# A graph attention layer on one core: the feed-forward bias product in four pieces, and new orders for the opening and the closing

## The chip, the core and the metric

The kernel runs on one core of a Trainium2 chip. The core has a matrix engine (TensorE, PE in the profile), three engines for elementwise work (VectorE or DVE, ScalarE or ACT, GpSimd or POOL), and SyncE (SP), which here only issues DMA transfers. Each engine runs its own program in order; engines wait for each other through counters (semaphores). The metric is the time of one execution on the device in microseconds, lower is better.

## The reference

A layer on 4 x 1024 tokens of 256 numbers as it stands; the kernel's own inputs are 64 graphs of 128 tokens, each with a 128 x 128 adjacency of zeros and ones. Eight heads of 32, a feed-forward width of 1024.

```python
normed = _layernorm(hidden, g1, b1)
q, k, v = heads(normed @ Wq + bq), heads(normed @ Wk + bk), heads(normed @ Wv + bv)
logits = einsum('bhnd,bhmd->bhnm', q, k) / sqrt(Hd) + (2.0 * adj - 1.0)
weights = softmax(logits) * (0.25 + 0.75 * adj)
weights = weights / maximum(weights.sum(-1), 1e-06)
hidden = hidden + (weights @ v) @ Wo + bo
h2 = _layernorm(hidden, g2, b2)
return hidden + gelu(h2 @ Wf1 + bf1) @ Wf2 + bf2
```

## The kernel before

**Units and pieces.** The work is cut into 16 units of 4 graphs (512 tokens). Every large product is made of three half-precision products (high x high, high x low, low x high), so each operand exists as a high part, mostly written by ScalarE, and a low part, by VectorE or GpSimd. For a unit u the steps are: `load_x`, `load_adj`; statistics and `normalise`; `norm_T(0, u, part)`, DMA transposes of both parts (unit 0 by TensorE); four `qk_piece`, two `val_piece`, `adj_transposes`; for each pair of graphs (pr = 0, 1) `rough_logits`, a `maximum` on VectorE, `shift_transposes` (one product that turns the maxima), a copy by ScalarE, and `logits`, in which the shift is taken off; for each graph j `add_adjacency`, `exp_of`, `weighted`, `p_hi_part`, `p_lo_part` and `mix_values`, then the division; per pair `att_hi`, `att_lo`, `att_T` (DMA transposes), `project`, `residual`; the second normalisation with `norm_T(1, u, part)`; eight `ff1_piece`, each followed by `gelu`, `h_hi_part`, `h_lo_part`; two blocks of four `ff2_piece` quarters; `finish`, `store`. A piece on TensorE is some 12 wide matmuls into a 512-column accumulator bank, a mix 24 narrow ones and 8 of one column.

**Order.** Every engine has its order written out by hand: `opening()` for the first units, a loop of 6 iterations (units interleaved: attention of a later unit with the feed-forward of an earlier one) in `iteration(i)`, and `closing()` for the last units. In the profiled execution TensorE leaves the opening at about 191 us and enters the closing at about 420 us. Three banks `flex[0..2]` are handed from piece to piece; `logit` holds one pair's logits; `mixed` holds the mixes and, at the start, the bias products.

**Waits.** A wait such as `pe.wait_ge(logit_moved, 2)` holds all that stands behind it on its engine. On SyncE too: a transposing DMA stands in the queue behind the loads that were issued ahead of it.

**The bias product.** The second normalisation's shift b2 is folded into the bias of the feed-forward: bf1 + b2 @ Wf1. It is one column per 128 outputs, 8 columns of two halves, each a one-column product in full precision (`shift_times`, profile line L2016); VectorE adds the result to the bias in `fold_ff1_bias`, and it is first needed by the first `gelu`. `mix_values(0, 0)` waits for it, since both use the bank `mixed`.

In the profile L2028 is every product through `accumulate` (qk, val, project, ff1, mix), L2086 the rough logits, L2091 the shift's transposition, L2098 and L2106 the logits, L2055 and L2060 TensorE's transposes, L2146 the second feed-forward product.

Of the kernel before, what the change touches and what calls it, by code (L numbers as in the profile page):

```python
# [9 lines left out]
ACT = mybir.ActivationFunctionType  # L10
# [4 lines left out]
def gnn_layer(nc, x, adj, Wq, bq, Wk, bk, Wv, bv, Wo, bo, g1, b1, g2, b2, Wf1, bf1, Wf2, bf2, out):  # L15
# [6 lines left out]
    FC = FF // P  # L22
# [5 lines left out]
    WS = 16.0  # L28
# [18 lines left out]
    with ctx:  # L47
# [127 lines left out]
        def _(sp):  # L175
# [54 lines left out]
            def opening():  # L230
                sp.wait_ge(x_loaded, 16)
                sp.wait_ge(x_loaded, 32)
                sp.wait_ge(norm_lo_ready[0], 1)
                sp.nop(nofuse=True)
                sp.wait_ge(val, 2)
                sp.nop(nofuse=True)
# [3 lines left out]
                norm_T(0, 1, 0)  # L240
                load_x(3)
                sp.wait_ge(x_loaded, 64)
                load_x(4)
                load_adj(1)
                sp.wait_ge(norm_hi_ready[0], 4)
                sp.nop(nofuse=True)
                sp.wait_ge(val, 4)
                sp.nop(nofuse=True)
                norm_T(0, 2, 0)
                sp.wait_ge(att_T_hi, 1)  # L250
                sp.nop(nofuse=True)
                att_T(0, 0, 0)
                sp.wait_ge(norm_lo_ready[0], 2)
                sp.nop(nofuse=True)
                sp.wait_ge(norm_lo_pool[0], 2)
                sp.nop(nofuse=True)
                norm_T(0, 2, 1)
                sp.wait_ge(x_loaded, 80)
                load_x(5)
                sp.wait_ge(att_lo_pool, 1)  # L260
                sp.nop(nofuse=True)
                att_T(0, 0, 1)
                sp.wait_ge(att_T_hi, 2)
# [5 lines left out]
                load_adj(2)  # L269
                sp.wait_ge(norm_hi_ready[0], 6)  # L270
                sp.nop(nofuse=True)
                sp.wait_ge(val, 6)
# [5 lines left out]
                att_T(1, 0, 0)  # L278
                sp.wait_ge(att_lo_pool, 2)
                sp.nop(nofuse=True)  # L280
                att_T(1, 0, 1)
                load_adj(3)
# [6 lines left out]
                sp.wait_ge(out_ready, 1)  # L289
                store(0, 0)  # L290
                load_x(6)
# [12 lines left out]
                store(0, 1)  # L304
                sp.wait_ge(att_T_hi, 6)
                sp.nop(nofuse=True)
                att_T(2, 1, 0)
# [3 lines left out]
                sp.wait_ge(norm_lo_ready[0], 4)  # L311
                sp.nop(nofuse=True)
                sp.wait_ge(val, 8)
                sp.nop(nofuse=True)
                sp.wait_ge(norm_lo_pool[0], 4)
                sp.nop(nofuse=True)
                norm_T(0, 4, 1)
                load_x(7)
                load_adj(4)
                norm_T(0, 4, 0)  # L320
                sp.wait_ge(norm_hi_ready[1], 4)
                sp.nop(nofuse=True)
                norm_T(1, 2, 0)
                sp.wait_ge(norm_lo_ready[1], 4)
                sp.nop(nofuse=True)
                norm_T(1, 2, 1)
                sp.wait_ge(att_T_hi, 7)
                sp.nop(nofuse=True)
                att_T(3, 0, 0)
                store(1, 0)  # L330
                sp.wait_ge(att_lo_pool, 4)
                sp.nop(nofuse=True)
                att_T(3, 0, 1)
                store(1, 1)
                sp.wait_ge(adj_T, 5)
                load_adj(5)
# [3 lines left out]
                att_T(3, 1, 0)  # L340
                load_x(8)
# [3 lines left out]
                sp.wait_ge(norm_lo_pool[0], 5)  # L345
                sp.nop(nofuse=True)
# [52 lines left out]
            def closing():  # L399
                sp.wait_ge(norm_lo_ready[1], 20)  # L400
                sp.nop(nofuse=True)
                norm_T(1, 10, 1)
                norm_T(1, 10, 0)
# [3 lines left out]
                sp.wait_ge(adj_T, 13)  # L407
                load_adj(13)
                store(9, 1)
# [3 lines left out]
                att_T(11, 0, 1)  # L413
                sp.wait_ge(val, 26)
                sp.nop(nofuse=True)
                norm_T(0, 13, 0)
# [6 lines left out]
                norm_T(1, 11, 0)  # L423
                sp.wait_ge(norm_lo_ready[1], 22)
                sp.nop(nofuse=True)
                norm_T(1, 11, 1)
                sp.wait_ge(att_lo_pool, 13)
                sp.nop(nofuse=True)
                att_T(12, 0, 1)
                att_T(12, 0, 0)  # L430
                store(10, 0)
# [8 lines left out]
                sp.wait_ge(norm_lo_pool[0], 14)  # L440
                sp.nop(nofuse=True)
                norm_T(0, 14, 1)
                norm_T(0, 14, 0)
                load_adj(14)
# [3 lines left out]
                norm_T(1, 12, 0)  # L448
                store(10, 1)
# [7 lines left out]
                sp.wait_ge(att_T_hi, 28)  # L457
                sp.nop(nofuse=True)
                att_T(13, 1, 0)
                sp.wait_ge(att_lo_ready, 14)  # L460
                sp.nop(nofuse=True)
                att_T(13, 1, 1)
                sp.wait_ge(val, 30)
# [7 lines left out]
                load_adj(15)  # L471
# [8 lines left out]
                att_T(14, 0, 0)  # L480
                sp.wait_ge(att_lo_pool, 15)
                sp.nop(nofuse=True)
                att_T(14, 0, 1)
                store(11, 1)
                sp.wait_ge(att_T_hi, 30)
                sp.nop(nofuse=True)
                att_T(14, 1, 0)
# [3 lines left out]
                sp.wait_ge(norm_hi_ready[1], 28)  # L491
                sp.nop(nofuse=True)
                norm_T(1, 14, 0)
                sp.wait_ge(norm_lo_ready[1], 28)
                sp.nop(nofuse=True)
                norm_T(1, 14, 1)
                sp.wait_ge(att_T_hi, 31)
                sp.nop(nofuse=True)
                att_T(15, 0, 0)
                sp.wait_ge(att_lo_pool, 16)  # L500
# [4 lines left out]
                att_T(15, 1, 0)  # L505
                sp.wait_ge(att_lo_ready, 16)
                sp.nop(nofuse=True)
                att_T(15, 1, 1)
                store(12, 0)
                store(12, 1)  # L510
# [4 lines left out]
                sp.nop(nofuse=True)  # L515
                norm_T(1, 15, 1)
                store(13, 0)
                store(13, 1)
# [1494 lines left out]
        def _(pe):  # L2013
# [1979 lines left out]
```

## Time and profile before

| | us |
|---|---|
| runs | 667.16, 665.72, 665.37 (median 665.72) |
| the profiled execution's own time | 668.27 |
| its span in the profile | 666.5 |
| TensorE busy | 633.8 (95%) |
| VectorE, ScalarE, GpSimd busy | 498.1, 530.5, 516.8 |

Mean granted clock of TensorE 0.986 of full speed. A busy share is a mean over the opening, the loop and the closing, which differ: TensorE has no idle time in the loop, and nearly all of its 32.7 us of idle time lie before 80 us, in single gaps of the closing, and at the end. Times below are microseconds from the start of the span; on TensorE the length of a row is from a matmul's start to its modelled end, so that neighbouring rows overlap and the distance of two starts is what a piece takes.

### The profile page before, as it was taken

Reading aid. Unit: us, or ns where it says so; the run is one execution under the profiler, and the core shown is the slowest. Engines: PE = TensorE matmul, PEld = TensorE weight load, DVE = VectorE, ACT = ScalarE, POOL = GpSimd, SP = SyncE. Lnnn points to the kernel's source line nnn. Section 1 sums busy time; section 2 is a strip of 40 time slices with the busy share of each in tenths; the row PEclk is TensorE's granted clock in tenths of the full one; section 3 lists DMA queues with packets and bytes.
Section 4 is the critical chain, followed back from the end, with each engine's and each line's share of the span. In section 5 each row is a group of like instructions: output and inputs, shape, how many; then the busy total and the mean of one; then the engine's idle time right before and its main releaser. Section 6 shows DMA issues by size and latency. Waiting matters only on the chain.

```text
span 666.5 us, 19894 instructions
## 1 busy us (share of the span) xinstructions
PE 633.8 (95%) x8228; PEld 443.7 (67%) x8228; DVE 498.1 (75%) x878; ACT 530.5 (80%) x841; POOL 516.8 (78%) x424
## 2 busy tenths in 40 slices
PE   5887799999999999999999999899999999999997
PEld 4654467576767758576776858576676767668655
DVE  5888897687888878788878888678787767767310
ACT  5677789788898889889898888888896798778661
POOL 2476689979888797988879797785978966786943
PEclk9987899999999999999999999999999999999999
DMA  8515042233342432323243333336502324311230
GB/s 214 173 50 112 1 81 65 62 84 95 91 64 73 95 77 50 79 75 75 71 94 79 73 68 79 56 73 81 97 18 48 65 48 84 55 41 33 64 95 32
DMA packets 129340, 49.52 MB, mean 74 GB/s; under 512 B 102016, under 2 KB 129024, under 8 KB 129280
## 3 DMA queue, kind: packets, MB, share of 16 engines
q1 hardware_dynamic: 128464, 47.87, 33.6%
q8 instruction: 45, 0.74, 0.5%
q10 hardware_dynamic: 816, 0.79, 0.4%
q14 instruction: 15, 0.12, 0.1%
HBM read 16.13 MB, written 8.39 MB: 37 GB/s over the span
## 4 chain that ended last, share of the span: by engine, by line
PE 49%; POOL 23%; issue 11%; ACT 8%; DMA 4%; DVE 3%; SPq 2%; POOLq 0%; DVEq 0%; ACTq 0%
PE flex L2028 27%; PE flex L2146 12%; POOL h_lo L580 7%; POOL p_lo L568 5%; PE mixed L2028 3%; POOL rstd L549 3%; POOL v_lo L563 2%; POOL minus_mean L546 2%; ACT nrm L1002 2%; PE logit L2106 2%; DMA nT_lo<-n_lo 2%; POOL hid L558 1%; POOL var_eps L547 1%; DMA aT_lo<-a_lo 1%; PE mixed L2016 1%
## 5 line engine op out<-in xcount | busy, mean ns | idle before, releaser
L568 POOL TENSOR_TENSOR p_lo<-p,p_hi 128x1024 f16<-128x1024 f32 x64 | 139.0, 2173 | 68.4 <-ACT p_hi L1037 68.2
L580 POOL TENSOR_TENSOR h_lo<-h,h_hi 128x512 f16<-128x512 f32 x128 | 147.8, 1174 | 39.2 <-ACT h_hi L1047 35.4
L2146 PE MATMUL flex<-wf_hi,h_hi 128*128 128x256 f16 x512 | 139.7, 273 | 1.2 <-ACT h L1043 0.8
L2146 PE MATMUL flex<-wf_hi,h_lo 128*128 128x256 f16 x512 | 139.5, 273 | 0.0
L2146 PE MATMUL flex<-wf_lo,h_hi 128*128 128x256 f16 x512 | 139.5, 273 | 0.0
L1043 ACT ACTIVATE h<-flex,bias_folded 128x512 f32<-128x512 f32 x128 | 87.5, 686 | 38.1 <-PE flex L2028 30.7
L2028 PE MATMUL flex<-nT_hi,wf_hi 128*128 128x512 f16 x256 | 97.2, 380 | 4.0 <-DMA nT_lo<-n_lo 3.6
L2028 PE MATMUL flex<-nT_hi,wf_lo 128*128 128x512 f16 x256 | 97.0, 379 | 0.0
L2028 PE MATMUL flex<-nT_lo,wf_hi 128*128 128x512 f16 x256 | 97.0, 379 | 0.0
L3043 DVE TENSOR_TENSOR p<-e,weight 128x1024 f32<-128x1024 f32 x64 | 84.2, 1331 | 3.7 <-ACT e L1034 3.6
L3038 DVE TENSOR_TENSOR e<-logit,adjT 128x1024 f32<-128x1024 f32 x64 | 76.6, 1214 | 9.8 <-PE logit L2106 9.2
L1047 ACT ACTIVATE h_hi<-h 128x512 f16<-128x512 f32 x128 | 78.8, 626 | 2.2
L1002 ACT ACTIVATE nrm<-hid,offset,rstd 128x256 f32<-128x256 f32 (+1 forms) x128 | 68.8, 589 | 14.6 <-POOL offset L552 14.5
L1037 ACT ACTIVATE p_hi<-p 128x1024 f16<-128x1024 f32 x64 | 67.2, 1050 | 14.6 <-DVE p L3043 12.2
L3033 DVE TENSOR_REDUCE shift<-logit 128x16 bf16<-128x2048 f32 x32 | 73.1, 2284 | 4.3 <-PE logit L2086 4.2
L1034 ACT ACTIVATE e<-e 128x1024 f32<-128x1024 f32 x64 | 65.4, 1046 | 3.4 <-DVE e L3038 3.3
L2146 PEld LDWEIGHTS flex<-wf_hi,h_hi 128*128 128x128 f16 x512 | 50.0, 98 | 10.4 <-ACT h L1043 1.3
L2146 PEld LDWEIGHTS flex<-wf_lo,h_hi 128*128 128x128 f16 x512 | 50.1, 98 | 6.2
L2146 PEld LDWEIGHTS flex<-wf_hi,h_lo 128*128 128x128 f16 x512 | 50.1, 98 | 5.8
L3006 DVE BATCH_NORM_STATS2 bn<-hid 128x6 f32<-128x256 f32 (+1 forms) x128 | 46.9, 412 | 5.0 <-DMA hid<-in_x 4.7
L3016 DVE TENSOR_TENSOR n_lo<-nrm,n_hi 128x512 f16<-128x512 f32 x45 | 42.6, 953 | 8.6 <-ACT n_hi L1008 8.0
L3073 DVE SCALAR_TENSOR_TENSOR hid<-flex,hid 128x512 f32<-128x512 f32 (+1 forms) x32 | 22.0, 688 | 35.2 <-PE flex L2146 34.5
(123 smaller groups left out, 1619.9 us busy)
## 6 DMA issues: line engine op xcount, KB each, us to landing
hid<-in_x SPq DMA_DIRECT2D x16, 512.0 KB, 4.0
out<-hid SPq DMA_DIRECT2D x32, 256.0 KB, 2.3
adj_sb<-in_adj SPq DMA_DIRECT2D x16, 256.0 KB, 3.0
h_hi<-in_L_gnn_Wf SPq DMA_DIRECT2D x1, 1024.0 KB, 8.9
h_lo<-in_L_gnn_Wf SPq DMA_DIRECT2D x1, 1024.0 KB, 11.2
aT_hi<-a_hi SPq DMA_TRANSPOSE x32, 2.4
aT_lo<-a_lo SPq DMA_TRANSPOSE x32, 2.4
nT_lo<-n_lo SPq DMA_TRANSPOSE x30, 3.1
```

The lines of the kernel that those rows point to most:

```text
L568: pool.tensor_tensor(p_lo[s][:, :], p32[s][:, :], p_hi[s][:, :], ALU.subtract).then_inc(p_lo_ready, 1)
L580: pool.tensor_tensor(h_lo[:, f, :], h32[:, f % 4, :], h_hi[:, f, :], ALU.subtract).then_inc(h_lo_pool, 1)
L1002: ins = act.activation(nrm[k][:, j, :], hid[:, bass.ds(u * U + j, 1), :].rearrange("p a n -> p (a n)"), ACT.Identity, bias=offset[k][:, j: ...
L1034: act.activation(e32[j][:, :], e32[j][:, :], ACT.Exp, scale=EXP_SCALE).then_inc(exp_ready, 1)
L1037: act.activation(p_hi[j % 2][:, :], p32[j % 2][:, :], ACT.Copy).then_inc(p_hi_ready, 1)
L1043: act.activation(h32[:, f % 4, :], of[:, :], ACT.Gelu, bias=bias_folded[:, 4 + f:5 + f], scale=1.0 / WS).then_inc(gelu_done, 1)
L1047: act.activation(h_hi[:, f, :], h32[:, f % 4, :], ACT.Copy).then_inc(h_hi_ready, 1)
L2028: mm = pe.matmul(dst, lhs, rhs, start=(n == 0), stop=(n == len(pairs) - 1))
L2146: mm = pe.matmul(dst[:, jj * D:(jj + 1) * D], lhs, rhs, start=(f == 0 and n == 0), stop=(f == FC - 1 and n == 2))
L3033: dve.tensor_reduce(shift[:, :].rearrange("p (r x) -> p r x", x=HD)[:, :, 0:2 * DC], logit[:, :].rearrange("p (r s q) -> p r s q", r=HC, q ...
L3038: dve.tensor_tensor(e32[j][:, :].rearrange("p (r c q) -> p r c q", r=HC, c=DC), logit_of(j % 2), adjT[:, j, :].unsqueeze(1).unsqueeze(1).t ...
L3043: dve.tensor_tensor(p32[j % 2][:, :].rearrange("p (h q) -> p h q", q=P), e32[j][:, :].rearrange("p (h q) -> p h q", q=P), weight[:, j, :]. ...
```

## The change

The bias product becomes a function of a part: two columns (8 matmuls) each. Part 0, with the two waits, stands between qk_piece(0, 3) and rough_logits(0, 0); parts 1 to 3 stand after logits(0, 0) and adj_transposes(1). The orders of `opening()` and `closing()` are new on all five engines, with the banks and the waits that go with them; the functions called are otherwise the same and are called as often. In the loop only two waits of TensorE on the two halves of one transposed block change places. The core of the diff:

```diff
-            def shift_in_ff1_bias():
-                pe.wait_ge(small_loaded, 80)
-                pe.wait_ge(w_loaded[4], 16)
-                for f in range(FC):
+            def shift_in_ff1_bias(part):
+                if part == 0:
+                    pe.wait_ge(small_loaded, 80)
+                    pe.wait_ge(w_loaded[4], 16)
+                for f in (2 * part, 2 * part + 1):
                     mm = shift_times(mixed[:, f:f + 1], raw_f1, 3, chunk(f))
-                mm.then_inc(f1_bias_made, 1)
+                if part == 3:
+                    mm.then_inc(f1_bias_made, 1)
...
+                shift_in_ff1_bias(0)
                 pe.wait_ge(qk_hi, 4)
                 rough_logits(0, 0)
+                pe.wait_ge(qk_lo, 3)
+                val_piece(0, 0, flex[1])
                 pe.wait_ge(qk_lo, 4)
-                val_piece(0, 0, flex[2])
+                val_piece(0, 1, flex[2])
                 pe.wait_ge(shift_ready, 1)
                 shift_transposes(0, 0)
-                val_piece(0, 1, flex[1])
                 pe.wait_ge(shift_rows_ready, 1)
                 logits(0, 0)
-                shift_in_ff1_bias()
+                pe.wait_ge(val_sum, 1)
+                pe.wait_ge(adj_loaded, 32)
+                adj_transposes(1, flex[1])
+                shift_in_ff1_bias(1)
+                shift_in_ff1_bias(2)
+                shift_in_ff1_bias(3)
                 pe.wait_ge(logit_moved, 2)
                 rough_logits(0, 1)
```

The other moves that are spoken of below, as orders without their waits:

```
TensorE, opening
  before  rough_logits(1,1)  qk_piece(2,0)  shift_transposes(1,1)  logits(1,1)  project(0,0)  project(0,1)
  after   rough_logits(1,1)  project(0,0)  qk_piece(2,0)  shift_transposes(1,1)  logits(1,1)  project(0,1)
  before  qk_piece(2,3)  norm_transposes(1,0,0)  mix_values(1,1)  norm_transposes(1,0,1)  rough_logits(2,0)
  after   qk_piece(2,3)  rough_logits(2,0)  mix_values(1,1)  norm_transposes(1,0,0)  adj_transposes(2)  norm_transposes(1,0,1)
  before  ff2_piece(0,1,3)  val_piece(3,0)  mix_values(2,2)  ff1_piece(1,0)  ff1_piece(1,1)
  after   shift_transposes(3,0)  ff2_piece(0,1,0)  ff2_piece(0,1,1)  logits(3,0)  ff2_piece(0,1,2)  ff2_piece(0,1,3)
          ff1_piece(1,0)  ff1_piece(1,1)  mix_values(2,2)
TensorE, closing
  before  qk_piece(11,3)  ff1_piece(9,0)  mix_values(10,2)
  after   qk_piece(11,3)  mix_values(10,2)  ff1_piece(9,0)
  before  rough_logits(14,1)  ff2_piece(12,0,0)  project(13,0)  shift_transposes(14,1)
  after   rough_logits(14,1)  ff1_piece(12,7)  project(13,0)  val_piece(14,0)  shift_transposes(14,1)
  before  ff2_piece(12,1,3)  qk_piece(15,3)  ff1_piece(13,0)  mix_values(14,2)
  after   qk_piece(15,3)  ff2_piece(12,1,2)  ff2_piece(12,1,3)  mix_values(14,2)  ff1_piece(13,0)
SyncE, opening
  before  norm_T(0,1)  load_x(3)  load_x(4)  load_adj(1)  norm_T(0,2,0)  att_T(0,0,0)  norm_T(0,2,1)  load_x(5)
          att_T(0,0,1)  att_T(0,1)  load_adj(2)  norm_T(0,3,0)
  after   load_adj(1)  load_x(3)  load_x(4)  norm_T(0,1)  load_x(5)  norm_T(0,2,0)  load_x(6)  load_adj(2)
          att_T(0,0,0)  att_T(0,0,1)  norm_T(0,2,1)  att_T(0,1)  load_adj(3)
  before  att_T(2,1)  norm_T(0,4,1)  load_x(7)  load_adj(4)  norm_T(0,4,0)
  after   load_x(7)  att_T(1,1)  load_adj(4)  norm_T(1,1)  att_T(2,0)  att_T(2,1)  norm_T(0,4,0)  norm_T(0,4,1)
```

Near the end, ff2_piece(15,0,0) waits for 127 gelu pieces and 124 low halves in place of 128 gelu pieces; project(15,0) goes ahead of ff1_piece(14,6).

## Rows read from the trace of the kernel before

**Rows 1.** Page, section 1: busy time, share of the span, number of instructions.
```profile
PE 633.8 (95%) x8228; PEld 443.7 (67%) x8228; DVE 498.1 (75%) x878; ACT 530.5 (80%) x841; POOL 516.8 (78%) x424
```

**Rows 2.** Windows: stretch, length, busy of each engine, PEclk, DMA share, GB/s.
```profile
40.00:50.00 10.00, 8.26 (x119) 5.01 (x117) 10.00 (x16) 10.00 (x15) 7.43 (x8) 1.00 0.01 3
50.00:60.00 10.00, 5.92 (x139) 3.39 (x139) 7.45 (x14) 8.17 (x13) 6.31 (x4) 0.71 0.74 145
...
240.00:400.00 160.00, 160.00 (x2173) 112.21 (x2171) 132.72 (x231) 138.27 (x220) 140.46 (x112) 1.00 0.33 76
...
650.00:666.50 16.50, 11.98 (x102) 9.53 (x100) 1.38 (x2) 2.48 (x4) 5.76 (x4) 0.96 0.10 33
```

**Rows 3.** Windows, finer, around the low clock.
```profile
27.00:30.00 3.00, 3.00 (x80) 2.90 (x69) 2.75 (x4) 0.87 (x1) 1.00 (x1) 1.00 0.58 112
...
31.00:37.00 6.00, 6.00 (x39) 4.00 (x40) 5.57 (x9) 3.41 (x5) 4.21 (x2) 0.50 0.66 186
...
55.00:61.00 6.00, 4.29 (x67) 2.18 (x63) 3.48 (x4) 3.81 (x7) 1.31 (x2) 0.50 0.75 157
```

**Rows 4.** Timeline of PE, 27 to 75: start, length, line, [idle before <-what ended it].
```profile
27.75 4.66 PE L2016 MATMUL mixed<-ln_cols,h_hi 128*128 128x1 f32 x32
32.34 0.61 PE L2086 MATMUL logit<-kT,qT 32*128 32x128 f16 x16
...
37.58 0.22 PE L2091 MATMUL logit<-ident_bf,shift 128*128 128x128 bf16 x1
...
39.17 0.19 PE L2028 MATMUL mixed<-v_hi,p_hi 128*128 128x33 f16 x1
...
39.98 0.38 PE L2028 MATMUL flex<-nT_hi,wq_hi 128*128 128x512 f16 x1
...
41.27 0.38 PE L2028 MATMUL flex<-nT_hi,wk_hi 128*128 128x512 f16 x1
...
56.53 0.59 PE L2028 MATMUL flex<-nT_hi,wq_hi 128*128 128x512 f16 x1 [1.34 <-DMA nT_lo<-n_lo]
...
74.33 0.41 PE L2055 MATMUL flex<-ident,nrm 128*128 128x128 f32 x2 [3.14 <-ACT nrm L1002]
```

**Rows 5.** Timeline of DVE, the second maximum and the later a_lo.
```profile
33.01 2.29 DVE L3033 TENSOR_REDUCE shift<-logit 128x16 bf16<-128x2048 f32 x1 [0.43 <-PE logit L2086]
...
59.90 0.69 DVE L3061 TENSOR_TENSOR a_lo<-att,a_hi 128x512 f16<-128x512 f32 x1 [2.36 <-DMA aT_lo<-a_lo]
```

**Rows 6.** Page, section 6: DMA issues, KB each, median us to landing.
```profile
h_hi<-in_L_gnn_Wf SPq DMA_DIRECT2D x1, 1024.0 KB, 8.9
...
aT_lo<-a_lo SPq DMA_TRANSPOSE x32, 2.4
```

**Rows 7.** Timeline of SP's DMA issues.
```profile
11.24 0.51 SPq L201 DMA_DIRECT2D h_hi<-in_L_gnn_Wf  x1
...
54.59 0.57 SPq L177 DMA_DIRECT2D hid<-in_x  x1
55.27 1.19 SPq L191 DMA_TRANSPOSE aT_lo<-a_lo  x1
...
143.88 7.23 SPq L186 DMA_TRANSPOSE nT_hi<-n_hi  x2
...
419.16 2.88 SPq L186 DMA_TRANSPOSE nT_hi<-n_hi  x1
```

**Rows 8.** Timeline of PE, the single stalls after 100.
```profile
118.60 0.18 PE L2028 MATMUL mixed<-v_hi,p_hi 128*128 128x33 f16 x1 [0.86 <-POOL v_lo L563]
...
148.72 0.38 PE L2028 MATMUL flex<-nT_hi,wq_hi 128*128 128x512 f16 x1 [0.89 <-issue]
...
425.40 0.38 PE L2028 MATMUL flex<-nT_hi,wf_hi 128*128 128x512 f16 x1 [1.86 <-DMA nT_lo<-n_lo]
...
561.75 0.23 PE L2091 MATMUL logit<-ident_bf,shift 128*128 128x128 bf16 x1 [0.79 <-DVE shift L3033]
...
581.00 0.38 PE L2028 MATMUL flex<-nT_hi,wf_hi 128*128 128x512 f16 x1 [0.64 <-DMA nT_lo<-n_lo]
```

More of the change, by code:

```diff
@@ L1136, in opening @@
                 att_hi(0, 1)
+                exp_of(1, 1)
+                act.wait_ge(offset_ready[0], 4)
+                normalise(0, 3, 0)
+                act.wait_ge(normed[0], 7)
+                act.wait_ge(nT_ready[0][0], 32)
+                norm_hi(0, 3, 0)
                 val_hi_part(1, 1)
@@ L1226, in opening @@
                 table_of(ACT.Exp)
+                act.wait_ge(qk, 15)
+                qk_hi_part(3, 2, flex[0])
+                act.wait_ge(logit_moved, 11)
+                exp_of(2, 2)
+                normalise(0, 4, 0)
                 act.wait_ge(gelu_done, 8)
@@ L2208, in opening @@
                 mix_values(0, 2)
+                pe.wait_ge(shift_ready, 3)
+                shift_transposes(1, 0)
                 pe.wait_ge(qk_lo, 8)
@@ L2216, in opening @@
                 rough_logits(1, 1)
+                pe.wait_ge(aT_ready[0], 16)
+                pe.wait_ge(aT_ready[1], 16)
+                project(0, 0, flex[2])
                 pe.wait_ge(nT_ready[0][0], 32)
                 pe.wait_ge(nT_ready[0][1], 32)
-                qk_piece(2, 0, flex[0])
+                qk_piece(2, 0, flex[1])
                 pe.wait_ge(shift_ready, 4)
@@ L2369, in opening @@
                 ff2_piece(1, 1, 1, flex[1])
+                pe.wait_ge(val_sum, 8)
+                pe.wait_ge(nT_ready[0][1], 64)
+                pe.wait_ge(nT_ready[0][0], 64)
+                qk_piece(4, 0, flex[0])
                 pe.wait_ge(p_lo_ready, 13)
@@ L2534, in closing @@
                 qk_piece(11, 3, flex[0])
+                pe.wait_ge(att_ready, 42)
+                pe.wait_ge(val_lo, 22)
+                mix_values(10, 2)
                 pe.wait_ge(qk_lo, 46)
@@ L2742, in closing @@
                 mix_values(13, 0)
+                pe.wait_ge(qk_lo, 57)
+                qk_piece(14, 3, flex[0])
                 pe.wait_ge(qk_lo, 58)
@@ L2816, in closing @@
                 mix_values(14, 1)
+                pe.wait_ge(qk_lo, 62)
+                qk_piece(15, 3, flex[0])
                 ff2_piece(12, 1, 2, flex[2])
                 ff2_piece(12, 1, 3, flex[2])
-                pe.wait_ge(qk_lo, 63)
-                qk_piece(15, 3, flex[1])
+                pe.wait_ge(att_ready, 58)
+                pe.wait_ge(p_lo_ready, 59)
+                mix_values(14, 2)
                 pe.wait_ge(nT_ready[1][0], 208)
                 pe.wait_ge(nT_ready[1][1], 208)
-                ff1_piece(13, 0, flex[0])
@@ L2835, in closing @@
+                ff1_piece(13, 2, flex[0])
+                pe.wait_ge(gelu_done, 106)
+                pe.wait_ge(adj_loaded, 256)
+                adj_transposes(15, flex[2])
+                pe.wait_ge(shift_ready, 31)
+                shift_transposes(15, 0)
+                ff1_piece(13, 3, flex[1])
+                pe.wait_ge(att_ready, 59)
                 pe.wait_ge(p_lo_ready, 60)
                 mix_values(14, 3)
-                pe.wait_ge(shift_ready, 31)
-                shift_transposes(15, 0)
@@ L2857, in closing @@
                 rough_logits(15, 1)
-                pe.wait_ge(resid_done, 29)
-                ff1_piece(13, 7, flex[1])
-                pe.wait_ge(gelu_done, 111)
+                pe.wait_ge(weight_ready, 16)
+                ff1_piece(13, 7, flex[2])
+                pe.wait_ge(gelu_done, 110)
+                project(14, 0, flex[1])
+                pe.wait_ge(gelu_done, 112)
                 pe.wait_ge(aT_ready[1], 480)
@@ L3803, in closing @@
                 attended(13, 3)
+                dve.wait_ge(rough_done, 30)
+                maximum(14, 1)
                 dve.wait_ge(att_T_hi, 28)
@@ L3879, in closing @@
                 att_lo(14, 1)
+                dve.wait_ge(logit_done, 31)
+                add_adjacency(15, 0)
+                add_adjacency(15, 1)
+                dve.wait_ge(rough_done, 32)
+                maximum(15, 1)
                 dve.wait_ge(proj_done, 29)
```

1961 lines of the change are left out of this document (952 added, 1009 removed).

## The prediction

> **What bounds the kernel now.** I read the page first: TensorE is busy 633.8 of 666.5 us, so 32.7 us of idle TensorE is everything that another order can win, unless it changes the clock [rows 1]. No operation is added or taken away, so only the idle time and the clock count. Next the windows, to see where the idle time lies. The loop has none: 160.00 busy of 160.00 from 240 to 400. In the opening TensorE is busy 5.92 of 10 us between 50 and 60, and between 40 and 50 VectorE and ScalarE are both busy 10.00 of 10, so there they set the pace. The end, 650 to 666.5, has 11.98 busy of 16.5 [rows 2]. Finer windows show the clock: at 1.00 (2.4 GHz) with TensorE 3.00 of 3.00 busy from 27 to 30, then at 0.50 (1.2 GHz) from 31 to 37 and again from 55 to 61 [rows 3]. Last come the timelines of TensorE, VectorE and SyncE's queue, in which a bracket gives the idle time ahead of an instruction and what ended it [rows 4, 5, 7, 8].
>
> The reader should see three kinds of idle time: a start that waits for the first loads and that no order here touches, a chain of short stalls up to 75 us in which VectorE, ScalarE and transposing DMAs feed TensorE by turns, and single stalls later, in an otherwise full TensorE, each with one late producer.
>
> **The split product.** It is now one row of 32 one-column products, 4.66 us from 27.75 [rows 4]; the four pieces are the same 32 products, 8 in each, so 4.66 / 4 = 1.17 us apiece. Piece 0 goes ahead of the first rough logits. It waits for a weight load that is issued at 11.24 and lands 8.9 later, near 20.1 [rows 6, 7]; TensorE gets there at about 21.5 (27.75 less some 6 us of value pieces, rough products, logits and waits that now come behind), so I put the wait at nothing; if the adjacency load that SyncE now issues early slows that landing, up to 1 us is lost, with the first rough logits queued behind it. Three pieces stay between the first logits and rough_logits(0,1), so that these come 1.17 us earlier in this place. Only the folded bias reads the product, and the first feed-forward piece comes some 45 us later: finishing it in a later piece costs nothing.
>
> **Opening up to 75 us.** From 32.34 rough_logits(0,1) moves to about 31.2. The gain doesn't run through: shift_transposes(0,1) at 37.58 comes after two other pieces, and then comes the stretch where VectorE and ScalarE are full [rows 2, 4]. I take nothing for it; bounds are 0 and 1.2. Near 55, project(0,0) is put ahead of shift_transposes(1,1), beside qk_piece(2,0), which filled that place alone at half clock and began after 1.34 us of waiting for a transposed block [rows 4]. I let the two cancel, useful work against a later shift. The long stall of 3.14 us before norm_transposes(1,0,0) hangs on normalise, after GpSimd's square root of the first residuals, and keeps its length. But rough_logits(2,0) and mix_values(1,1) now run ahead of it. A mix takes 39.98 - 39.17 = 0.81, a rough product some 0.3 (half of its 0.61 at half clock): 1.1 [rows 4]. The stall starts about 0.35 later by my walk through the new order, which leaves **0.75** (bounds 0 and 1.1).
>
> **Single stalls behind it** [rows 8]. A piece of TensorE work takes 41.27 - 39.98 = 1.29 us [rows 4].
> - mix_values(2,2) waited 0.86 for GpSimd's low part of the values. Now four quarters and two feed-forward pieces stand ahead of it after the shift: **0.86** (bounds 0 and 0.86).
> - qk_piece(4,0) at 148.72 waited 0.89. Its high transpose was issued at 143.88, behind a load of x and one of the adjacency [rows 7]. Both loads are now issued far earlier: **0.89**.
> - ff1_piece(9,0) waited 1.86 behind a transpose whose issue took 2.88 on SyncE at 419.16 [rows 7]. The block doesn't land earlier; mix_values(10,2), 0.81, goes ahead as it does in the loop: **0.81**.
> - shift_transposes(14,1) waited 0.79 for the maximum, behind two pieces; three stand there now, 1.29 more: **0.79**.
> - ff1_piece(13,0) waited 0.64; a mix and more are put ahead: **0.64**.
> The loop itself keeps its order but for two waits on the same transposes that change places: nothing, as no work stands between them. The end keeps its order apart from project(15,0). The first last quarter waits for less, but the next one still waits for the last low half: nothing (bounds 0 and 0.8).
>
> The sum is 0.75 + 0.86 + 0.89 + 0.81 + 0.79 + 0.64 = 4.74 us. A stall that is filled by moving work leaves a gap where the work came from. I can't price these one by one; bounds are nothing and the whole 4.74. I deduct a quarter, 1.2, since most moves go into stretches where TensorE is at 160.00 of 160.00 and the work has several microseconds to spare. That leaves 3.5. The profiled execution's own time is 668.27 (its span and 1.8 around it), so 664.8 by it; the median of the runs, 665.72, lies 2.55 below, which makes **662.2 us**.
>
> **The clock, weighed.** From 31 to 37 TensorE ran at half clock although it had been busy all the time from 27 to 30, most of it with the one-column products; these 6.0 us at 0.50 are 3.0 us of work at 1.00 [rows 3, 4]. What of it could be won is less: the maximum that shift_transposes(0,1) needs ends at 33.01 + 2.29 = 35.30, so 37.58 - 35.30 = 2.3 at most [rows 4, 5]. If the one-column row brings the clock down, cutting it to 3.5 us with wide work around it may keep the clock up. I put 0 into the sum, because three quarters of the row stand together still, straight after narrow logits.
> The Trainium skill, "TensorE: Matmul & The Clock Gate", section "What's actually happening", says that the clock is throttled unless TensorE was busy lately. The row doesn't agree at face value, since a full TensorE was throttled; by the page's rule alone the split changes nothing in the clock and the sum stays, by the row it could give those 2.3.
>
> **Rivals.**
> *The forecast*, 662.2, chance 0.48; own range 660.4 to 664.2: no deduction and 0.6 more from the bounds of the opening, or a deduction of 2.4 and 0.8 lost at the weight load.
> *It comes back* (0.25): the opening ends level, since VectorE and ScalarE at 10.00 of 10 hand the delay on, and the stalls at 118 and 148 reappear at other producers. Only 0.81 + 0.79 + 0.64 = 2.24 remain, less 1.2: 664.7. For it speaks that an idle engine moves around in such chains; against it that after 80 us TensorE has slack nearly everywhere.
> *SyncE's queue gets in the way* (0.15), which is slower. The loads of x(6) and of adjacency 2, 512 and 256 KB, now go ahead of the first attention transposes. Before, aT_lo issued at 55.27 behind one load of 512 KB at 54.59 freed its reader at 59.90, 4.6 later, against 2.4 as the median [rows 5 to 7]: 2.2 for 512 KB, 3.3 for 768. TensorE's project(0,0) waits for it, and behind that now stand qk_piece(2,0) and shift_transposes(1,1); at half clock the added piece is 2.6. Together 5.9, and if the idle time brings another low stretch like 55 to 61 (4.29 busy, so 2.1 lost [rows 3]) 8.0. 665.72 - 3.5 + 5.9 = 668.1, with the clock 670.2; I take 669. It decides once shift_transposes(1,1) starts later than about 63. Against it: the loads are issued as soon as their buffers are free, perhaps 10 us ahead, and would have landed.
> *The clock stays up* (0.12): 662.2 - 2.3 = 659.9, by the row above.
>
> **How the numbers follow.** 0.3%, 2.0 us, is about what a measurement of this kernel can tell from no change: faster is below 663.7, slower above 667.7. The forecast gives 0.44 faster and 0.04 same; "comes back" 0.03, 0.20 and 0.02 slower; the queue 0.03 same and 0.12 slower; the clock 0.10 and 0.02 same. Faster 0.57, same 0.29, slower 0.14. The range reaches from the clock's case with no deduction and the 1.2 of rough_logits(0,1), 657.5, to the lower price of the queue's case with a little more, 668.5; I leave out its low-clock end.
>
> **What would show it.** Right: no idle time before mix_values(2,2), qk_piece(4,0), shift_transposes(14,1) and ff1_piece(13,0); about 1 us before ff1_piece(9,0); loop iterations of 38.1 us; TensorE idle some 29 us in all. Wrong: shift_transposes(1,1) later than before, aT_lo landing more than 5 us after its issue, a clock of 0.50 in a place where it was 1.00, or rather no 0.50 at 31 to 37; new stalls of over 1 us after 80.

## The result

The changed kernel took 662.0 us in the median of 12 runs (659.29 to 664.19), the kernel before, run beside it, 667.56 (664.8 to 671.45). The ratio is 0.9914, interval 0.989 to 0.9937: faster by 5.7 us (4.2 to 7.3). In a second measurement, listed below with the experiments, it was 0.9937 (0.9912 to 0.9962), 4.2 us. The prediction, 662.2 us in 657.5 to 668.5, holds the time; it had worked with a change of 3.5 us.

The page of the changed kernel, section 1, answers to [rows 1]:

```profile
PE 629.9 (95%) x8228; PEld 443.0 (67%) x8228; DVE 501.4 (76%) x878; ACT 531.9 (80%) x841; POOL 514.6 (78%) x424
```

TensorE's idle time went from 32.7 to 660.9 - 629.9 = 31.0 us, only 1.7 less, and its busy time fell by 3.9 for the same 8228 matmuls. The second cannot be work that has gone. Of it, 3.2 lie in the opening: there TensorE was busy for 15.0 us at half clock before 80 us, and is for 9.3 now, which is worth 2.9. The closing has 0.7, at a clock of 1.00. The windows show the stages (stretch, length, busy PE, PEld, DVE, ACT, POOL, PEclk, DMA share, GB/s), to be read against [rows 2, 3]:

```profile
40.00:50.00 10.00, 7.86 (x183) 5.25 (x182) 10.00 (x20) 8.39 (x14) 5.71 (x5) 1.00 0.20 34
50.00:60.00 10.00, 4.94 (x59) 3.16 (x56) 8.02 (x11) 5.92 (x9) 4.93 (x7) 0.66 1.02 154
240.00:400.00 160.00, 160.00 (x2143) 111.44 (x2139) 133.75 (x234) 138.38 (x219) 139.44 (x110) 1.00 0.34 78
650.00:660.90 10.90, 7.63 (x70) 6.60 (x68) 1.38 (x2) 0.00 (x0) 0.54 (x1) 0.95 0.15 50
```

```profile
27.00:30.00 3.00, 3.00 (x57) 2.90 (x44) 3.00 (x4) 2.30 (x4) 2.67 (x3) 1.00 0.87 239
31.00:37.00 6.00, 4.70 (x43) 2.54 (x47) 5.45 (x9) 4.18 (x7) 4.28 (x3) 0.72 0.32 99
55.00:61.00 6.00, 4.43 (x39) 2.67 (x43) 3.80 (x5) 4.32 (x8) 0.09 (x1) 0.67 0.50 102
```

The loop is full as before. From 50 to 60 TensorE is busy even less, 4.94 in place of 5.92. From 31 to 37 the mean clock is 0.72 in place of 0.50: the first stretch at 1.2 GHz lasts 3.4 us here, 6.8 in the profile of before. The timeline of TensorE in the opening, beside [rows 4] (start, length, line, in brackets the idle time before and what ended it):

```profile
27.84 0.28 PE L2021 MATMUL mixed<-ln_cols,h_hi 128*128 128x1 f32 x2
...
30.51 0.29 PE L2093 MATMUL logit<-kT,qT 32*128 32x128 f16 x8
...
36.07 0.22 PE L2098 MATMUL logit<-ident_bf,shift 128*128 128x128 bf16 x1
...
56.20 0.37 PE L2033 MATMUL flex<-wo_hi,aT_hi 128*128 128x256 f16 x1 [3.66 <-DMA aT_lo<-a_lo]
...
73.07 0.47 PE L2062 MATMUL flex<-ident,nrm 128*128 128x128 f32 x1 [0.67 <-ACT nrm L1005]
```

rough_logits(0,1) starts at 30.51, 1.8 earlier, shift_transposes(0,1) 1.5 earlier. Then project(0,0) waits 3.66 us for a transposed block, a stall that was not there. SyncE's queue shows why:

```profile
47.97 0.58 SPq L177 DMA_DIRECT2D hid<-in_x  x1
48.59 0.54 SPq L181 DMA_DIRECT2D adj_sb<-in_adj  x1
49.23 1.62 SPq L191 DMA_TRANSPOSE aT_hi<-a_hi  x1
50.95 1.24 SPq L191 DMA_TRANSPOSE aT_lo<-a_lo  x1
```

The 768 KB are issued at 47.97 and 48.59, just ahead of the transposes at 49.23 and 50.95, the later of which lands only when project(0,0) starts, near 56. Later single stalls, beside [rows 8], and those of the end:

```profile
134.89 0.27 PE L2033 MATMUL flex<-wo_hi,aT_hi 128*128 128x256 f16 x1 [0.81 <-DMA aT_hi<-a_hi]
...
423.26 0.38 PE L2033 MATMUL flex<-nT_hi,wf_hi 128*128 128x512 f16 x1 [0.80 <-DMA nT_lo<-n_lo]
...
554.14 0.22 PE L2098 MATMUL logit<-ident_bf,shift 128*128 128x128 bf16 x1
...
576.66 0.38 PE L2033 MATMUL flex<-nT_hi,wf_hi 128*128 128x512 f16 x1 [0.33 <-DMA nT_lo<-n_lo]
...
625.39 0.28 PE L2153 MATMUL flex<-wf_hi,h_hi 128*128 128x256 f16 x1 [0.41 <-POOL h_lo L579]
...
635.08 0.39 PE L2033 MATMUL flex<-nT_hi,wf_hi 128*128 128x512 f16 x1 [0.35 <-DMA nT_lo<-n_lo]
...
648.29 0.28 PE L2153 MATMUL flex<-wf_hi,h_hi 128*128 128x256 f16 x1 [1.36 <-POOL h_lo L579]
```

The end in the kernel before:

```profile
640.63 0.38 PE L2028 MATMUL flex<-nT_hi,wf_hi 128*128 128x512 f16 x1 [1.07 <-DMA nT_lo<-n_lo]
...
651.93 0.28 PE L2146 MATMUL flex<-wf_hi,h_hi 128*128 128x256 f16 x1 [0.78 <-ACT h L1043]
...
653.83 0.28 PE L2146 MATMUL flex<-wf_hi,h_hi 128*128 128x256 f16 x1 [0.41 <-POOL h_lo L580]
```

ff1_piece(9,0) waits 0.80 in place of 1.86, shift_transposes(14,1) no longer, ff1_piece(13,0) 0.33 in place of 0.64, ff1_piece(15,0) 0.35 where it was 1.07, but with 0.41 now before ff2_piece(14,0,1). At the end ff2_piece(15,0,1) waits 1.36 for the last low half, where two waits of 0.78 and 0.41 stood. mix_values(2,2) and qk_piece(4,0) start without a wait, but project(2,1) at 134.89 waits 0.81, ff1_piece(0,0) 0.92 and project(3,1) 0.58.

Read off TensorE's timelines, the loop is entered at 188.73 (before 190.74), takes 229.39 (229.24), and the closing from its first mix to the start of the last piece 238.04 (241.72). So 2.0 us of this pair of executions lie in the opening and 3.7 in the closing.

### The profile page after: what moved, and what is told of

It is laid out like the page before. It is cut to its first block, busy times and chain, and to the rows that moved or that the text cites. A ratio compares the mean times of both kernels' runs of the same rounds, so it can differ in the third digit from the quotient of the medians.

```text
span 660.9 us, 19885 instructions
## 1 busy us (share of the span) xinstructions
PE 629.9 (95%) x8228; PEld 443.0 (67%) x8228; DVE 501.4 (76%) x878; ACT 531.9 (80%) x841; POOL 514.6 (78%) x424
## 4 chain that ended last, share of the span: by engine, by line
PE 44%; POOL 22%; issue 13%; DMA 8%; ACT 7%; SPq 4%; DVE 3%; POOLq 0%; ACTq 0%; DVEq 0%
PE flex L2033 24%; PE flex L2153 12%; POOL h_lo L579 6%; POOL p_lo L567 5%; DMA hid<-in_x 3%; PE mixed L2033 2%; DMA nT_lo<-n_lo 2%; POOL rstd L548 2%; DMA aT_lo<-a_lo 2%; POOL v_lo L562 2%; POOL hid L557 2%; PE logit L2113 2%; ACT nrm L1005 1%; POOL var_eps L546 1%; POOL minus_mean L545 1%
## 5 line engine op out<-in xcount | busy, mean ns | idle before, releaser
L567 POOL TENSOR_TENSOR p_lo<-p,p_hi 128x1024 f16<-128x1024 f32 x64 | 140.8, 2203 | 57.7 <-ACT p_hi L1040 57.6
L3046 DVE TENSOR_TENSOR p<-e,weight 128x1024 f32<-128x1024 f32 x64 | 82.7, 1307 | 2.8 <-ACT e L1037 2.6
L3019 DVE TENSOR_TENSOR n_lo<-nrm,n_hi 128x512 f16<-128x512 f32 x45 | 44.8, 1002 | 9.4 <-ACT n_hi L1011 8.8
```

The source lines that it names most:

```text
L567: pool.tensor_tensor(p_lo[s][:, :], p32[s][:, :], p_hi[s][:, :], ALU.subtract).then_inc(p_lo_ready, 1)
L3046: dve.tensor_tensor(p32[j % 2][:, :].rearrange("p (h q) -> p h q", q=P), e32[j][:, :].rearrange("p (h q) -> p h q", q=P), weight[:, j, :]. ...
```

## The experiments

Two theories stand against each other. By the first, both halves of the pair are what the new orders do, the opening's through a shorter low clock, which the cut product could have made. By the second, the closing does nearly all, and the opening's 2 us are a matter of which executions were profiled. "Entry" and "closing" are the numbers just defined, in us and from one profile of each kernel; "low" is the length of the first stretch at half clock after 29 us, in windows of half a microsecond.

| kernel | median us (runs) | ratio to before, interval | low | entry | closing |
|---|---|---|---|---|---|
| before, in the four measurements | 667.56, 666.22, 666.6, 666.31 | | 6.8 | 190.74 | 241.72 |
| changed | 662.0 (12) | 0.9914, 0.989 to 0.9937 | 3.4 | 188.73 | 238.04 |
| changed, again | 661.54 (7) | 0.9937, 0.9912 to 0.9962 | 3.4 | 187.24 | 238.15 |
| opening only | 665.55 (12) | 0.9985, 0.997 to 1.0001 | 6.8 | 189.16 | 242.14 |
| closing only | 662.27 (6) | 0.9942, 0.9919 to 0.9964 | 3.4 | 187.39 | 239.02 |
| split alone | 666.42 (12) | 1.0, 0.9983 to 1.0018 | 6.8 | 187.03 | 242.69 |
| one row | 661.72 (6) | 0.9932, 0.9909 to 0.9955 | 3.4 | 188.31 | 237.20 |
| loads later | 659.69 (5) | 0.9887, 0.9868 to 0.9906 | 6.8 | 187.05 | 237.62 |
| last quarters | 661.79 (6) | 0.9929, 0.9912 to 0.9947 | 3.4 | 188.09 | 236.21 |
| three back | 663.19 (9) | 0.9952, 0.9932 to 0.9971 | 6.8 | 189.25 | 239.28 |
| both | 658.73 (6) | 0.9895, 0.9873 to 0.9917 | 3.4 | 187.48 | 236.78 |
| att_lo first | 662.57 (1) | | 3.4 | 187.35 | 239.16 |
| wide, order of before | 667.09 (1) | | 0 | 190.31 | 241.38 |
| wide pieces, changed order | 658.68 (1) | | 0 | 185.20 | 238.14 |

**Opening only, closing only.** All five engines' `opening()` of one kernel with all five `closing()` of the other.

```diff
# opening only: on the changed kernel, for each engine
-            def closing():    # of the changed kernel
+            def closing():    # of the kernel before
# closing only: on the kernel before, for each engine
-            def closing():    # of the kernel before
+            def closing():    # of the changed kernel
```

> The changed opening with the closing of before, on all five engines. From the two traces: the loop is entered 2.01 us earlier (188.73 against 190.74), although TensorE's idle time in the opening rises by 1.2 us; 2.9 us come from the clock. If opening and closing add up, this kernel is 2.0 us below before (ratio 0.997), its loop entry is within 0.5 us of 188.7 and its closing shows the stalls of before again (1.86 before ff1_piece(9,0), 0.79 before shift_transposes(14,1)). The rival, that the two depend on each other: the closing's stalls shrink or grow with the earlier entry, and the gain is below 1 or above 3.5 us.

> The opening of before (the bias product in one row) with the changed closing. From the traces the changed closing takes 238.0 us from its first mix to TensorE's last piece, against 241.7 before. If the parts add up, 3.5 us below before (ratio 0.9947), the loop is entered near 190.7, and the stalls before ff1_piece(9,0) at about 0.8, ff2_piece(15,0,1) at about 1.4 are those of the changed kernel. The rival: the closing gains only after an opening that also moved the loads and the transposes, so under 1.5 us.

The closing alone gives 0.9942, 3.9 us. The opening alone gives 0.9985, 1.0 us, with an interval from 2.0 us to nothing. They add up within their intervals. The closings as the profiles have them:

```profile
418.49:660.63 242.14, 235.17 (x2936) 164.36 (x2934) 153.62 (x259) 182.75 (x293) 179.45 (x146) 1.00 0.32 60
```

```profile
416.69:655.71 239.02, 234.84 (x2936) 164.60 (x2935) 155.10 (x259) 183.02 (x292) 179.75 (x146) 1.00 0.30 61
```

TensorE is busy 235.17 of 242.14 with the closing of before and 234.84 of 239.02 with the changed one: 2.8 us of idle time less here. The entry tells the other half: with the opening of before it is 187.39, within the range of the six profiles of the changed opening with no other edit in it (188.73, 187.24, 189.16, 188.09, 189.25, 187.35). The low stretch lasts 3.4 us there, where the same order had 6.8 in the first profile. So the shorter low clock in the pair was not the new order's.

The runs' own clocks tell the same without a profile, since each run has a mean granted clock. It is 0.986 or 0.987 in 15 of the 49 runs of before beside the experiments, 0.989 or 0.990 in 24 and 0.992 in 10; of the changed kernel's 19 runs it is 0.987 in 5, 0.989 or 0.990 in 13 and 0.991 in one. The change doesn't keep the clock up. Among the runs at 0.989 and 0.990 alone, closing only is 4.0 us below before in the mean (5 runs against 12), opening only 0.4 (8 against 12).

The entry goes with all the low time before 80 us, of which the column has the first of up to three stretches. Together they last 17.1 us in the profiles of before, opening only and three back, which enter at 190.74, 189.16 and 189.25, and 13.7 us in the other nine with one-column products, which enter at 187.03 to 188.73. At 13.7 the changed opening (187.24 to 188.73) is no earlier than closing only and split alone (187.39, 187.03); at 17.1 it is some 1.5 earlier than the one profile of before.

**Split alone, one row.** The cut by itself, and all but the cut.

```diff
# split alone (on before)
+                shift_in_ff1_bias(0)
                 pe.wait_ge(qk_hi, 4)
                 rough_logits(0, 0)
...
-                shift_in_ff1_bias()
+                shift_in_ff1_bias(1)
+                shift_in_ff1_bias(2)
+                shift_in_ff1_bias(3)
# one row (on changed)
-                shift_in_ff1_bias(0)
                 pe.wait_ge(qk_hi, 4)
...
+                shift_in_ff1_bias(0)
                 shift_in_ff1_bias(1)
```

> Before with nothing changed but the bias product: piece 0 ahead of rough_logits(0,0), pieces 1 to 3 where the whole row stood. If cutting the row is what shortens the first stretch at half clock (7 us before, 3.5 after the change, 3.4 against 1.6 us of work lost), this kernel shows a short stretch too and enters the loop 1 to 2 us earlier. The rival, that the order around it does it: the stretch stays at about 7 us, rough_logits(0,1) comes about 0.8 earlier, and the loop entry moves by less than 0.5.

> The changed kernel with all four pieces in one row in the place of pieces 1 to 3, all else as changed. If the cut matters, the low clock starts before 31 and lasts about 7 us, and the loop is entered 1 to 2 us later, near 190.5. The rival, that the order around it does it: the stretch stays at 3.5 us, one piece (0.85) is added ahead of rough_logits(0,1), which had 1.0 us of waiting behind it, and the loop entry stays within 0.5 of 188.7.

The cut alone leaves the time where it was (1.0, interval 0.9983 to 1.0018) and the low stretch at 6.8; without it the changed kernel keeps its gain (0.9932) and 3.4. The first theory falls on both sides. The early entry of the split's profile (187.03), which has no third low stretch, is not borne out by its 12 runs; a single entry scatters by some 2 us.

**Wide products.** The one-column products replaced by full-precision products of 512 columns, about as long together. Both kernels leave b2 out of the feed-forward bias, and a product of weights stands in its place.

```diff
# wide, order of before
-                for f in range(FC):
-                    mm = shift_times(mixed[:, f:f + 1], raw_f1, 3, chunk(f))
+                for f in range(5):
+                    mm = pe.matmul(mixed[:, :], raw_f1[:, f % DC, chunk(f)], raw_f1[:, f % DC, 0:512], start=True, stop=True)
# wide pieces, changed order: one such product for each part
-                for f in (2 * part, 2 * part + 1):
-                    mm = shift_times(mixed[:, f:f + 1], raw_f1, 3, chunk(f))
+                mm = pe.matmul(mixed[:, :], raw_f1[:, part % DC, chunk(part)], raw_f1[:, part % DC, 0:512], start=True, stop=True)
```

> Before with five full-precision products of 512 columns in the place of the 32 one-column products, so TensorE is as long busy there (4.3 us at full clock) but with wide work; b2 is left out of the feed-forward bias and a product of weights stands in its place. If the one-column products bring the clock down from 30 on, there is no stretch at 0.50 between 30 and 38. If it is the idle gaps ahead of them, from 20 to 26, the stretch stays, 3.5 or 7 us long as in the looks so far.

> The changed kernel with one full-precision product of 512 columns in the place of each of the four pieces (0.86 us each against 0.85); b2 is left out of the feed-forward bias and a product of weights stands in its place. If one-column products bring the clock down, no stretch at 0.50 between 29 and 38, as in the kernel before with wide products. If their absence there was chance, a stretch of 3.5 or 7 us shows here.

The windows of the order of before with wide products, and then of the changed order with wide pieces:

```profile
27.00:30.00 3.00, 3.00 (x35) 1.46 (x23) 2.74 (x4) 1.26 (x2) 0.53 (x1) 1.00 0.75 146
...
31.00:37.00 6.00, 5.63 (x128) 3.61 (x128) 5.88 (x13) 4.46 (x7) 4.85 (x3) 1.00 0.65 199
```

```profile
27.00:30.00 3.00, 3.00 (x14) 1.40 (x10) 3.00 (x4) 2.69 (x4) 2.36 (x2) 1.00 0.98 254
...
31.00:37.00 6.00, 5.01 (x117) 3.70 (x118) 6.00 (x9) 5.18 (x9) 4.67 (x3) 1.00 0.28 87
```

The clock stays at 1.00 there in both, where all twelve profiles with one-column products have a stretch at 0.50 that begins between 29.8 and 33.4, latest in one row. The stretches that begin near 52 and 72 stay. In the order of before the entry (190.31) shows no gain: a later stall has grown (1.99 before qk_piece(4,0), 0.89 in [rows 8]), and a new low stretch of 3.4 us follows it. In the changed order the entry is 185.20, 2 us ahead of the earliest of the six profiles named above. These are one profile and one run each, so what the clock saves there is not timed.

**Loads later.** Two loads on SyncE's queue put back behind the attention transposes in the changed kernel.

```diff
                 norm_T(0, 2, 0)
-                sp.wait_ge(x_loaded, 96)
-                load_x(6)
-                load_adj(2)
...
                 att_T(0, 1, 1)
+                sp.wait_ge(x_loaded, 96)
+                load_x(6)
+                load_adj(2)
```

> The changed kernel with the loads of x(6) and adjacency 2 put behind the four transposes att_T(0,0,*), att_T(0,1,*) on SyncE's queue. In the three looks at the changed opening TensorE waits 3.2 to 4.0 us at project(0,0) for the transposed attention. If the 768 KB ahead of it are the cause, that wait falls under 1.5 us and shift_transposes(1,1) comes 2 us earlier. Whether the time follows: theory one, the wait only takes the place of the later ones (rough_logits(2,0) 1.85, normalise), so the median stays within 1 us of the changed kernel's; the rival, the queue's price is paid in full and 2 to 3 us come back (ratio to before near 0.988).

TensorE's timeline has the wait before project(0,0) at 1.16, and SyncE's queue has the transposes free of the loads:

```profile
54.44 0.37 PE L2033 MATMUL flex<-wo_hi,aT_hi 128*128 128x256 f16 x1 [1.16 <-DMA aT_lo<-a_lo]
```

```profile
49.60 1.20 SPq L191 DMA_TRANSPOSE aT_hi<-a_hi  x1
50.96 2.10 SPq L191 DMA_TRANSPOSE aT_lo<-a_lo  x1
...
57.92 0.58 SPq L177 DMA_DIRECT2D hid<-in_x  x1
58.55 0.50 SPq L181 DMA_DIRECT2D adj_sb<-in_adj  x1
```

The ratio is 0.9887 against 0.9914 and 0.9937 for the changed kernel: 1.8 to 3.3 us come back; the interval touches the first of the two and lies below the second. At the stall itself it is 2.0 to 2.8 us, and I take the price of the loads' place as about 2. The expectation that later waits would swallow it was wrong: rough_logits(2,0) waits 1.86 as in the changed kernel, and all behind it comes earlier.

Part of the time is the clock. The first low stretch is 6.8 us here, but the second, from 54.2, only 3.4, where the changed kernel's lasts 6.8. Four of the five runs have a mean clock of 0.992, which none of the changed kernel's 19 has. The one at 0.989 is 5.4 us below the runs of before at 0.989 and 0.990 beside it, the changed kernel's at these clocks, in its second measurement, 4.6, so at an equal clock some 0.8 is left, from a single run. Whether the loads' place costs the clock too is not shown. Nor is it shown whether the transposes waited for their place in the queue or for the DMA engines, whose share is 1.02 from 50 to 60 in the changed kernel and 0.62 here; loads issued from another engine were not run.

**Three back, att_lo first.** In "three back" three of TensorE's moves in the closing are undone; in "att_lo first" the second of them, and the order of two instructions on VectorE.

```diff
# three back
-                mix_values(10, 2)
                 ff1_piece(9, 0, flex[2])
+                mix_values(10, 2)
...
-                val_piece(14, 0, flex[1])
                 shift_transposes(14, 1)
+                val_piece(14, 0, flex[1])
...
-                project(15, 0, flex[2])
                 ff1_piece(14, 6, flex[1])
                 ff1_piece(14, 7, flex[2])
+                project(15, 0, flex[0])
# att_lo first: the middle one, and on VectorE
-                maximum(14, 1)
                 att_lo(13, 1)
+                maximum(14, 1)
```

> The changed kernel with three moves of the closing undone on TensorE: mix_values(10,2) behind ff1_piece(9,0), val_piece(14,0) behind shift_transposes(14,1), project(15,0) behind ff1_piece(14,7) in another bank. If each move filled the stall behind it, the stalls return: about 1.8 before ff1_piece(9,0) in place of 0.8, 0.8 before shift_transposes(14,1) in place of 0, 1.05 before ff1_piece(15,0) in place of 0.35, the closing takes 240.5 in place of 238.0 and the time rises by 2.5 us (ratio to before 0.995). The rival, that GpSimd's, ScalarE's and SyncE's new closing orders made the gain: the closing stays below 239.

> The changed kernel with VectorE's att_lo(13,1) ahead of maximum(14,1), as before the change, and val_piece(14,0) behind shift_transposes(14,1). With TensorE's move alone undone the stall there did not return. If VectorE's order is what removed it, it returns with this edit, 0.5 to 0.8 us before shift_transposes(14,1), since att_lo waits for a transposing DMA. If not, it stays at nothing.

TensorE in "three back", then in "att_lo first", then VectorE there:

```profile
423.80 0.38 PE L2033 MATMUL flex<-nT_hi,wf_hi 128*128 128x512 f16 x1 [1.77 <-DVE kT L3029]
...
554.16 0.22 PE L2098 MATMUL logit<-ident_bf,shift 128*128 128x128 bf16 x1
...
636.67 0.39 PE L2033 MATMUL flex<-nT_hi,wf_hi 128*128 128x512 f16 x1 [0.93 <-DMA nT_lo<-n_lo]
```

```profile
552.83 0.23 PE L2098 MATMUL logit<-ident_bf,shift 128*128 128x128 bf16 x1 [1.18 <-DVE shift L3036]
```

```profile
549.88 0.69 DVE L3064 TENSOR_TENSOR a_lo<-att,a_hi 128x512 f16<-128x512 f32 x1 [1.59 <-ACT a_hi L1043]
550.49 2.28 DVE L3036 TENSOR_REDUCE shift<-logit 128x16 bf16<-128x2048 f32 x1
```

VectorE in the kernel before, in the same place:

```profile
558.80 0.69 DVE L3061 TENSOR_TENSOR a_lo<-att,a_hi 128x512 f16<-128x512 f32 x1 [2.62 <-DMA aT_lo<-a_lo]
559.41 2.28 DVE L3033 TENSOR_REDUCE shift<-logit 128x16 bf16<-128x2048 f32 x1
```

And in the changed kernel:

```profile
550.34 2.29 DVE L3036 TENSOR_REDUCE shift<-logit 128x16 bf16<-128x2048 f32 x1 [0.70 <-PE logit L2093]
552.54 0.95 DVE L3064 TENSOR_TENSOR a_lo<-att,a_hi 128x512 f16<-128x512 f32 x1
```

The stall before ff1_piece(9,0) returns, 1.77. The one before ff1_piece(15,0), 0.93, does too, but the 0.41 before ff2_piece(14,0,1) is gone with it: together they are 0.93 here, 0.76 in the changed kernel and 1.07 before, and closing only, with project(15,0) moved, has 0.90 and nothing. So that move is worth at most 0.3. The stall before shift_transposes(14,1) doesn't return, until VectorE takes att_lo first again: there att_lo waits 1.59 for its high part, the maximum starts behind it at 550.49, and TensorE waits 1.18. With TensorE's move alone, VectorE's order as before, no kernel was run. My estimate is that it would have been enough: the piece that it adds, 1.29, is longer than these 1.18. The closing of "three back" is 239.28, not 240.5: 1.2 of some 4 us belong to these moves of TensorE, and the ratio, 0.9952, is 1 to 2.5 us above the changed kernel's two.

**Last quarters, both.** One quarter of the second block goes ahead of the one that waits for the last low half; "both" has this and the later loads.

```diff
                 ff2_piece(15, 0, 0, flex[2])
+                ff2_piece(15, 1, 0, flex[0])
                 pe.wait_ge(h_lo_pool, 128)
                 ff2_piece(15, 0, 1, flex[2])
...
-                ff2_piece(15, 1, 0, flex[1])
-                ff2_piece(15, 1, 1, flex[1])
+                ff2_piece(15, 1, 1, flex[0])
```

> The changed kernel with ff2_piece(15,1,0), in another bank, ahead of ff2_piece(15,0,1), which waits 1.36 us for the last low half in every look at the changed closing. If nothing but TensorE sets the end, the wait goes and the time falls by 1.3 us (ratio to before 0.9894). The rival: the first half is finished and stored 1.3 us later relative to the last, the store of the second half follows as before, and the gain is under 0.5.

> Both single edits that gained a stall each: the loads of x(6) and adjacency 2 behind the attention transposes, and ff2_piece(15,1,0) ahead of ff2_piece(15,0,1). If they add up: 1.8 us for the loads (0.9887 against 0.9914) and 1.3 us by the trace for the quarters, so a ratio to before near 0.987, and about 3 us under the changed kernel measured beside it. The rival, that the second gain is only in the trace: no difference to the loads alone, 0.9887.

> The changed kernel once more, beside the one with both edits. By the measurement so far 0.9914 to before. Its profile is a second look at the same order: if the length of the low clock is a matter of the execution, the first stretch can come out at 3.5 or at 7 us, and the loop entry moves with it by up to 2 us; if it is set by the order, 3.5 us and an entry within 0.5 of 188.7.

With the quarter moved, TensorE has no wait there, and the closing is 236.21 and 236.78 in the two profiles, 1.3 to 1.9 below the changed kernel's 238.04 and 238.15, though one row and loads later, with the same closing as the changed kernel, have 237.20 and 237.62. The timing can't tell it (0.9929 between 0.9914 and 0.9937; with the loads 0.9895 against 0.9887 without). Both edits together have the lowest median here of a kernel that computes the layer in full, 658.73 us, 2.8 below the changed kernel beside it; by the ratio to before, loads later alone is level with it. Whether the quarters add anything stays open. The second profile of the changed kernel has the same low stretch, 3.4, and yet an entry 1.5 us earlier than the first.

## Why the prediction was right, point by point

**What bounds it.** Right in that idle time of TensorE in the opening and the closing is what the orders change. The loop took 228.9 to 229.7 us in all twelve profiles with one-column products. The time was met to 0.2 us partly by luck: the forecast stood on a median of 665.72 from three runs of before, which ran at 667.56 beside the changed kernel. The change was 5.7 us, and 4.2 in the second measurement, where 3.5 had been forecast.

**The closing.** Right in kind, too small in size: 0.81 + 0.79 + 0.64 = 2.24 before the deduction; the closing alone measured 3.9 us (2.4 to 5.4), 3.7 in the first pair of profiles. By terms: ff1_piece(9,0) 1.06 in place of 0.81; shift_transposes(14,1) 0.79 as said; ff1_piece(13,0) 0.31 in place of 0.64. The last of these is one profile's: in the second profile of the changed kernel the wait is 0.75, in closing only there is none. Not in the sum were ff1_piece(15,0), 1.07 - 0.35 = 0.72, and 0.30 + 0.21 + 0.15 of small stalls that I had not written down. New are 0.41 before ff2_piece(14,0,1), which is most of those 0.72 in another place, and 0.17 at the last quarters, so the deduction was too much here. Together 3.0; TensorE's busy time in the closing also falls by 0.7 in this pair (235.40 to 234.73) and by 0.3 between the two closings shown above, for which I have no cause.

**The step that was incomplete in it** is "behind two pieces; three stand there now, 1.29 more". The size came true, but the cover was not needed for it. Before, VectorE took a_lo at 558.80, after 2.62 us of waiting for a transposed block, and the maximum only behind it; in the changed order the maximum comes first, and with that the stall is gone without the cover. I counted cover on TensorE, which by my estimate above would have done as well, and did not see that the late thing was an instruction queued behind a wait on VectorE.

**The opening.** 0.75 + 0.86 + 0.89 = 2.5 was too much: the opening alone measured 1.0 us, between 2.0 and nothing. The stalls named did go, and the deduction for "a gap where the work came from" belongs here: 0.86 + 0.89 went after 78 us, and 0.92 + 0.81 + 0.58 = 2.3 came; in the second profile of the changed kernel it is 0.94 + 0.21. The 0.89 was no fixed cost of the old order: closing only, which has the opening of before, shows no wait before qk_piece(4,0), and split alone 0.47. Of the 3.14 before norm_transposes(1,0,0) 0.67 is left, but rough_logits(2,0), moved ahead of it, now waits 1.85: 0.6 is won, near the 0.75. The piece of the product, put at 4.66 / 4 = 1.17, takes some 0.85 at a clock of 1.00, since the 4.66 mixed both levels; nothing in the sum hung on it.

**The queue.** This is where the sum of the opening failed first: "I let the two cancel" put the move of project(0,0) at nothing, and it waits 3.66 us. The queue was given 0.15 as a rival, with 5.9 us, and against it that the loads "would have landed". They had not: they are issued 1.3 to 3 us ahead of the transposes. The stall of 3.2 to 4.0 us was there in every profile with the loads ahead of the transposes, and cost about 2 us, not 5.9. Two of my signs of being wrong came: shift_transposes(1,1) starts at 60.14 in place of 59.04 (61.96 at the latest, in three back; never at 63), and aT_lo lands 5.2 us after its issue. I had charged the piece at half clock as lost, though it is work that is done.

**The clock.** The rival's premise held: the one-column products bring the clock down here, wide products don't. That the cut might keep it up was wrong, and the sum's 0 right. The 3.4 against 6.8 us at half clock in the two profiles is no effect of the change, since either order shows both, and the runs' mean clocks show none either. The rule of the Trainium skill, "TensorE: Matmul & The Clock Gate", section "What's actually happening", that the clock is throttled unless TensorE was busy lately, did not decide it by the busy share that the profile shows: that is 3.00 of 3.00 from 27 to 30 in [rows 3] and with wide products too, and only the first was throttled.

**Offsetting.** The sum of 4.74 was near (3.9 + 1.0 measured in the halves) because a closing that gave 1.7 more than its terms met an opening that gave 1.5 less. The deduction of 1.2 then made the change too small, and the slower runs of before in that measurement brought the time back to 662.

## What to carry to other kernels

When a stall has a late producer, follow that producer's own queue first: twice the order of another engine's instructions was a cure by itself (VectorE's maximum behind a waiting copy, SyncE's transposes behind loads), with no more cover on the waiting engine. A load moved early must land, not only be issued, before what stands behind it in its queue is needed. A stall that shrinks may have moved: add up the waits around it before crediting a move. And a pair of profiles is not a measurement of a part: swap the part alone, time it, and compare runs at the same mean clock where the clock changes between executions.

## What the runs showed of the hardware

One-column full-precision products, although TensorE counts as busy all through them, were followed by a stretch at a granted clock of 0.50 in all twelve profiles, beginning during their row or up to 1.5 us behind it; products of 512 columns in the same place, of about the same length, in neither of two. The stretch lasted 3.4 us in seven profiles and 6.8 us in five, with the same order giving both. It does not decide the entry by itself: loads later and both have 6.8 and 3.4 us and enter the loop at 187.05 and 187.48, because the second stretch is 3.4 us in the one and 6.8 in the other. Runs of one kernel come at three levels of the mean granted clock, 0.986 or 0.987, 0.989 or 0.990, and 0.991 or 0.992.
